# Splitting the first loads of an eight-core transformer kernel and re-cutting its warm-up products

## The edit

The weights are loaded in two transfers of 128 KB, one for each row chunk, each with a semaphore of its own, and VectorE splits them chunk by chunk. Context chunk 0 is loaded in two halves by token, both from ScalarE's queue; ScalarE's copies and VectorE's remainders go by the same three pieces. The warm-up takes its zeros from a constant that the program's preamble writes, doesn't wait for VectorE, and has 10 products (20 passes). The projection begins with the parts that need only tokens 0 to 255, and has two more zero products (two passes each), one before the wait for the second half and one before the wait for the low parts.

```diff
-WARM_UP, KEEP_WARM = 13, (2, 1)
+WARM_UP, KEEP_WARM = 10, (2, 1)
+BRIDGE_BANK = 1
+CTX_PIECES = [(0, 0, 256), (0, 256, 512), (1, 0, 512)]
...
-        def load_context(eng, c):
-            eng.dma_start(RAW[:, 0, c * S:(c + 1) * S], ctx_in[:, c * S:(c + 1) * S]).then_inc(ctx_ld[c], 16)
+        def load_context(eng, n):
+            c, a, b = CTX_PIECES[n]
+            eng.dma_start(RAW[:, 0, c * S + a:c * S + b], ctx_in[:, c * S + a:c * S + b]).then_inc(ctx_ld[n], 16)
...
-                sp.dma_start(RAW[:, 1, 0:512], wa_in).then_inc(raw_ld[1], 16)
-                load_context(sp, 1)
+                for c in range(CC):
+                    sp.dma_start(RAW[:, 1, c * 256:(c + 1) * 256], wa_in[:, c * 256:(c + 1) * 256]).then_inc(wa_ld[c], 16)
+                load_context(sp, 2)
                 sp.dma_start(COLS[:, :], cols_in).then_inc(cols_ld, 16)
                 sp.wait_ge(ctx_ld[0], 16)
+                sp.wait_ge(wa_ld[0], 16)
...
                 load_context(act, 0)
-                for c in range(CC):
-                    act.wait_ge(ctx_ld[c], 16)
-                    nc.scalar.activation(CTh[:, c, :], RAW[:, 0, c * S:(c + 1) * S], ACT.Copy).then_inc(ctx_hi, 1)
+                load_context(act, 1)
+                for n, (c, a, b) in enumerate(CTX_PIECES):
+                    act.wait_ge(ctx_ld[n], 16)
+                    nc.scalar.activation(CTh[:, c, a:b], RAW[:, 0, c * S + a:c * S + b], ACT.Copy).then_inc(ctx_hi, 1)
...
-                nc.vector.memset(ZEROS, 0.0).then_inc(zeros, 1)
-                dve.wait_ge(raw_ld[1], 16)
-                nc.vector.tensor_copy(WAh.rearrange("p c n -> p (c n)"), RAW[:, 1, 0:512]).then_inc(wa_hi, 1)
-                dve.wait_ge(wa_hi, 1)
-                nc.vector.tensor_tensor(WAl.rearrange("p c n -> p (c n)"), RAW[:, 1, 0:512],
-                                        f32(WAh.rearrange("p c n -> p (c n)")), ALU.subtract).then_inc(wa_lo, 1)
                 for c in range(CC):
-                    dve.wait_ge(ctx_hi, c + 1)
-                    nc.vector.tensor_tensor(CTl[:, c, :], RAW[:, 0, c * S:(c + 1) * S], f32(CTh[:, c, :]),
+                    dve.wait_ge(wa_ld[c], 16)
+                    nc.vector.tensor_copy(WAh[:, c, :], RAW[:, 1, c * 256:(c + 1) * 256]).then_inc(wa_hi, 1)
+                for c in range(CC):
+                    dve.wait_ge(wa_hi, c + 1)
+                    nc.vector.tensor_tensor(WAl[:, c, :], RAW[:, 1, c * 256:(c + 1) * 256], f32(WAh[:, c, :]),
+                                            ALU.subtract).then_inc(wa_lo, 1)
+                for n, (c, a, b) in enumerate(CTX_PIECES):
+                    dve.wait_ge(ctx_hi, n + 1)
+                    nc.vector.tensor_tensor(CTl[:, c, a:b], RAW[:, 0, c * S + a:c * S + b], f32(CTh[:, c, a:b]),
                                             ALU.subtract).then_inc(ctx_lo, 1)
...
-                pe.wait_ge(zeros, 1)
-                keep_warm(WARM_UP, 0, ZEROS)
+                zeros = nc.const_aps.tensor(0.0, [P, P], F32)
+                keep_warm(WARM_UP, BRIDGE_BANK, zeros)
                 pe.wait_ge(setup, 4)
...
                 pe.wait_ge(wa_hi, 1)
                 pe.wait_ge(ctx_hi, 1)
-                for part in range(3):
-                    project(part, WAh, CTh, 0)
+                project(1, WAh, CTh, 0)
+                project(0, WAh, CTh, 0, slice(0, S // 2))
+                keep_warm(1, BRIDGE_BANK, zeros)
+                pe.wait_ge(ctx_hi, 2)
+                project(0, WAh, CTh, 0, slice(S // 2, S))
+                project(2, WAh, CTh, 0)
                 pe.wait_ge(wa_lo, 1)
                 for part in range(3):
                     project(part, WAl, CTh, 0)
-                pe.wait_ge(ctx_lo, 1)
+                keep_warm(1, BRIDGE_BANK, zeros)
+                pe.wait_ge(ctx_lo, 2)
                 for part in range(2):
                     project(part, WAh, CTl, 0)
-                pe.wait_ge(ctx_hi, 2)
+                pe.wait_ge(wa_hi, 2)
+                pe.wait_ge(ctx_hi, 3)
                 project(0, WAh, CTh, 1)
+                pe.wait_ge(wa_lo, 2)
                 project(0, WAl, CTh, 1)
                 project(1, WAh, CTh, 1)
-                pe.wait_ge(ctx_lo, 2)
+                pe.wait_ge(ctx_lo, 3)
                 project(0, WAh, CTl, 1).then_inc(a_qk_mm, 1)
```

More of the change, by code:

```diff
@@ L238, in values @@
             return v[:, 0], v[:, 1]
-        warm, zeros = sem("warm"), sem("zeros")
+        warm = sem("warm")
         setup, cols_ld, tanh_done, gqk_done, ln_shift = (sem(n) for n in ("setup", "cols_ld", "tanh_done", "gqk_done", "ln_shift"))
@@ L246, in build @@
         first_ld, first_hi, a_k_hi = sem("first_ld"), sem("first_hi"), sem("a_k_hi")
-        ctx_ld = [sem(f"ctx_ld{c}") for c in range(CC)]
+        ctx_ld = [sem(f"ctx_ld{n}") for n in range(len(CTX_PIECES))]
+        wa_ld = [sem(f"wa_ld{c}") for c in range(CC)]
         ctx_hi, ctx_lo, wa_hi, wa_lo = (sem(n) for n in ("ctx_hi", "ctx_lo", "wa_hi", "wa_lo"))
@@ L292, in raw_of @@
             slot = (i + 2) % RAW_SLOTS
-            return slot, (i + 2) // RAW_SLOTS + (slot > 0)
+            return slot, (i + 2) // RAW_SLOTS + (slot == 2)
         def parts(tile):
@@ L539, in build @@
         SIL = WORK[:, 0:512]
-        ZEROS = WORK[:, 0:P]
         Hh, Hl = (QH[:, k, :].rearrange("p (i n) -> p i n", i=IC) for k in range(2))
@@ L588, in _ @@
             def _(sp):
-                sp.dma_start(RAW[:, 1, 0:512], wa_in).then_inc(raw_ld[1], 16)
-                load_context(sp, 1)
+                for c in range(CC):
+                    sp.dma_start(RAW[:, 1, c * 256:(c + 1) * 256], wa_in[:, c * 256:(c + 1) * 256]).then_inc(wa_ld[c], 16)
+                load_context(sp, 2)
                 sp.dma_start(COLS[:, :], cols_in).then_inc(cols_ld, 16)
                 sp.wait_ge(ctx_ld[0], 16)
+                sp.wait_ge(wa_ld[0], 16)
                 sp.dma_start(RAW[:, raw_of(0)[0], 0:512], tile_source(TILES[0])[:, 0:512]).then_inc(first_ld, 16)
-                sp.wait_ge(ctx_ld[1], 16)
+                for n in range(1, len(CTX_PIECES)):
+                    sp.wait_ge(ctx_ld[n], 16)
                 for i, tile in enumerate(TILES):
@@ L597, in _ @@
                         sp.dma_start(X[:, 0, :], x_in[0:P, :]).then_inc(x_ld[0], 16)
-                        sp.wait_ge(ctx_lo, CC)
+                        sp.wait_ge(ctx_lo, len(CTX_PIECES))
                     if i == 2:
                         sp.dma_start(X[:, 1, :], x_in[P:2 * P, :]).then_inc(x_ld[1], 16)
-                        sp.wait_ge(wa_lo, 1)
+                        sp.wait_ge(wa_lo, CC)
                     if i >= RAW_SLOTS:
@@ L1230, in keep_warm, with project @@
                     for _ in range(products):
-                        nc.tensor.matmul(PS[:, bank, 0:P], source[:, :], source[:, :], start=True, stop=True)
-                pe.wait_ge(zeros, 1)
-                keep_warm(WARM_UP, 0, ZEROS)
+                        nc.tensor.matmul(PS[:, bank, 0:P], source, source, start=True, stop=True)
+                zeros = nc.const_aps.tensor(0.0, [P, P], F32)
+                keep_warm(WARM_UP, BRIDGE_BANK, zeros)
                 pe.wait_ge(setup, 4)
-                def project(part, weights, rows, c):
-                    j, cols, bank = QK_PARTS[part]
+                def project(part, weights, rows, c, cols=None):
+                    j, every, bank = QK_PARTS[part]
+                    cols = cols or every
                     return nc.tensor.matmul(PS[:, bank, cols], weights[:, c, j * P:(j + 1) * P], rows[:, c, cols],
-                                            start=c == 0 and weights is WAh and rows is CTh, stop=c == CC - 1 and rows is CTl)
+                                            start=c == 0 and weights is WAh and rows is CTh and cols.start == every.start,
+                                            stop=c == CC - 1 and rows is CTl)
                 pe.wait_ge(wa_hi, 1)
                 pe.wait_ge(ctx_hi, 1)
-                for part in range(3):
-                    project(part, WAh, CTh, 0)
+                project(1, WAh, CTh, 0)
[4 more added lines that the diff above has]
+                project(2, WAh, CTh, 0)
                 pe.wait_ge(wa_lo, 1)
@@ L1566, in _ @@
                 first_expert_bias()
-                keep_warm(KEEP_WARM[0], O_BANK, IDENT)
+                keep_warm(KEEP_WARM[0], O_BANK, IDENT[:, :])
                 for n in range(2):
                     ln_transpose_half(pe, 0, n)
-                keep_warm(KEEP_WARM[1], O_BANK, IDENT)
+                keep_warm(KEEP_WARM[1], O_BANK, IDENT[:, :])
                 wait_tile(pe, ("w1", 0))
```

## What the kernel has to compute

```python
x = x + tanh(g_xattn[0]) * L0_xattn(layernorm(x), ctx, Wq, bq, Wk, bk)
x = x + tanh(g_ffn[0])   * L0_swiglu(layernorm(x), w_gate_up, w_down)
x = x + tanh(g_xattn[1]) * L1_xattn(layernorm(x), ctx, Wq, Wk, Wv, Wo, gq, gk)   # 16 heads
x = x + tanh(g_ffn[1])   * L1_moe(layernorm(x), ...)                            # top 2 of 8, and a shared expert

# L0_xattn starts with the part that matters here, the projections of the context
query = einsum('bnc,dc->bnd', ctx, Wq) + bq      # 512 tokens, 256 -> 128
key   = einsum('bnc,dc->bnd', ctx, Wk) + bk
attention = softmax(einsum('bnd,bmd->bnm', query, key))
```

## The kernel as it stood

| what | value |
| --- | --- |
| time, median of 3 runs | 317.87 us (317.76 to 317.9) |
| the profiled execution's own time | 315.69 us |
| its span | 314.0 us (the eight cores: 313.0, 313.9, 313.0, 313.8, 314.0, 314.0, 313.8, 313.3) |
| TensorE busy | 308.8 us (98% of the span), 97% of the chain that ended last |
| VectorE, ScalarE, GpSimd busy | 230.3, 215.0, 150.7 us |
| first loads, issue to landing | context chunk 0 5.3 us, weights 5.1 us |

### One profiled run, no edit

One profiled execution on the slowest core, in us unless ns is written; L12 is line 12 of the kernel. 1 busy time (PEld: TensorE's weight loads), 2 busy tenths in 40 slices (PEclk: granted clock), 3 DMA queues, 4 the chain that ended last, 5 costly groups with the idle time before them and its releaser, 6 DMA issues.

```text
span 314.0 us, 5442 instructions; the slowest of 8 cores (313.0 to 314.0 us)
## 1 busy us (share of the span) xinstructions
PE 308.8 (98%) x1989; PEld 278.6 (89%) x1989; DVE 230.3 (73%) x412; ACT 215.0 (68%) x374; POOL 150.7 (48%) x113
## 2 busy tenths in 40 slices
PE   7999999999999999999999999999999999999996
PEld 6888899989989989888999999999988899998995
DVE  2798678755654645878988888999898568897654
ACT  3586786775875764768878686897776656947640
POOL 1347793196198297491545362453334543353500
PEclk9999999999999999999999999999999999999999
DMA  3833426836636527323222313123200516464601
GB/s 122 246 101 103 135 72 198 211 109 182 176 83 191 189 74 219 115 80 123 68 76 69 134 29 108 67 70 134 69 0 1 175 46 192 153 229 150 230 38 67
DMA packets 11456, 37.92 MB, mean 121 GB/s; under 512 B 1547, under 2 KB 1803, under 8 KB 11430
## 3 DMA queue, kind: packets, MB, share of 16 engines
q1 hardware_dynamic: 11286, 37.32, 38.5%
q10 hardware_dynamic: 144, 0.26, 0.3%
HBM read 37.05 MB, written 0.52 MB: 120 GB/s over the span
## 4 chain that ended last, share of the span: by engine, by line
PE 97%; DMA 2%; DVE 0%; ACT 0%; issue 0%
PE PS L153 18%; PE PS L155 18%; PE PS L154 18%; PE PS L414 14%; PE PS L1423 5%; PE PS L1449 2%; PE PS L1413 2%; PE PS L1409 2%; PE PS L1450 2%; PE PS L1452 2%; PE PS L1410 2%; PE PS L474 2%; PE PS L1328 2%; DMA RAW<-ctx_t 2%; PE PS L1398 1%; PE PS L1268 1%
## 5 line engine op out<-in xcount | busy, mean ns | idle before, releaser
L329 POOL TENSOR_TENSOR W_lo<-RAW,W_hi 128x1024 fp32r<-128x1024 f32 x34 | 82.0, 2416 | 65.4 <-ACT W_hi L319 63.9
L319 ACT ACTIVATE W_hi<-RAW 128x1024 fp32r<-128x1024 f32 x64 | 67.8, 1061 | 17.4 <-DMA RAW<-wd 10.2
L153 PE MATMUL PS<-XTh,W_hi 128*128 128x256 f32 x200 | 56.9, 284 | 0.0
L155 PE MATMUL PS<-XTh,W_lo 128*128 128x256 f32 x200 | 56.6, 283 | 0.0
L154 PE MATMUL PS<-XTl,W_hi 128*128 128x256 f32 x200 | 56.6, 283 | 0.0
L329 DVE TENSOR_TENSOR W_lo<-RAW,W_hi 128x1024 fp32r<-128x1024 f32 x30 | 39.9, 1335 | 15.7 <-ACT W_hi L319 15.3
L154 PEld LDWEIGHTS PS<-XTl,W_hi 128*128 128x128 f32 x200 | 38.3, 192 | 0.6
L153 PEld LDWEIGHTS PS<-XTh,W_hi 128*128 128x128 f32 x200 | 38.3, 192 | 0.6
L155 PEld LDWEIGHTS PS<-XTh,W_lo 128*128 128x128 f32 x200 | 38.3, 192 | 0.0
L414 PE MATMUL PS<-W_hi,CTX_OR_PROBS 128*128 128x512 f32 x120 | 32.7, 395 | 0.0
L526 POOL TENSOR_TENSOR RK<-SSK,NHALF 128x4 f32<-128x4 f32 x16 | 20.2, 1264 | 23.8 <-DVE SSK L511 23.8
(11 more groups left out here) (199 smaller groups left out, 800.8 us busy)
## 6 DMA issues: line engine op xcount, KB each, us to landing
RAW<-wb SPq DMA_DIRECT2D x24, 512.0 KB, 4.1
RAW<-wd SPq DMA_DIRECT2D x20, 512.0 KB, 4.3
RAW<-wc SPq DMA_DIRECT2D x16, 512.0 KB, 4.0
RAW<-wkv SPq DMA_DIRECT2D x7, 512.0 KB, 5.3
RAW<-wkv SPq DMA_DIRECT2D x2, 256.0 KB, 2.9
X<-x SPq DMA_DIRECT2D x2, 256.0 KB, 5.5
RAW<-ctx_t ACTq DMA_DIRECT2D x1, 256.0 KB, 5.3
RAW<-wa SPq DMA_DIRECT2D x1, 256.0 KB, 5.1
```

The costliest lines, as they stand in the source:

```text
L153: nc.tensor.matmul(out, a_hi, b_hi, start=first, stop=False)
L155: return nc.tensor.matmul(out, a_lo, b_hi, start=False, stop=last)
L319: nc.scalar.activation(parts(TILES[i])[0], RAW[:, slot, :], ACT.Copy).then_inc(w_hi, 1)
L329: ops.tensor_tensor(lo, RAW[:, raw_of(i)[0], :], f32(hi), ALU.subtract).then_inc(w_lo[LO_ON_VECTOR[i]], 1)
```

## Timing with the edit

The edit hardly moved the run time (+0.13%).

The kernel after takes 318.21 us (median of 21 runs), the kernel before 317.75 us on the same chip in as many runs: a ratio of 1.0013 (95% interval 1.0007 to 1.0019), 0.46 us slower. The profiled execution took 318.54 us at a span of 316.8 us. Runs in which a die was disturbed, as happens under either kernel, are left out of the ratios and of the counts of runs in the table of the experiments, and stay in the medians, which they move by at most 0.2 us. In each of the 19 others of the kernel after, the time is 1.7 to 1.8 us more than the longest span.

The account below looks back on a forecast made before the run. TensorE, busy 98% of the span, was taken as the bound, so earlier first work should reach the end. For the slowest core the terms summed to about -0.25 us, 317.87 to 317.6 us, with a range of 316.8 to 318.5 us.

Parts of the forecast that it names:

- half-size pieces let core 4 begin 0.3 to 0.9 us earlier: Projection start on core 4: TensorE idled 1.08 us awaiting context chunk 0; half-size pieces should start it 0.3 to 0.9 us earlier.
- the late cores gain 0 to 0.5 us less one issue slot: Cores bound by context chunk 1's undivided load, such as core 5: gain 0 to 0.5 us, less one issue slot.
- issue slot: Context chunk 1's load is issued behind one more weight load: estimated 0.4 us, part of which the transfer itself hides.
- the early cores win 0.5 to 1 us: Cores limited by the warm-up, such as core 0: six zero passes fewer free TensorE about 1.1 us earlier, winning 0.5 to 1 us.
- VectorE's part doesn't shrink: VectorE's two context remainders, 1.29 us before, still end on chunk 1, and the products feeding the keys wait for them.
- The rival, TensorE at half speed through the projection: After 20 passes and a gap, projection products run at half speed: some 1.5 us more, 319.2 us; slower by over 0.2%: 0.16.

## Afterwards

### Why the prediction was wrong

It said: no change that can be told, 317.6 us; measured were 318.21 us, which lies in the stated range and within 0.2% of before, but clearly on the slower side: the forecast had the wrong sign, and that the time still fell into the range says nothing for its sum. With the whole change on another chip the loss was 0.75 us (ratio 1.0027, interval 1.0013 to 1.0042).

**The main cause.** The division lets the load behind the projection's go out too early. SyncE issues the first half of layer 1's value weights (256 KB) as soon as context chunk 0 has arrived; with the change it waits only for the first half of that chunk and the first weight chunk, and issues at 4.04 us on the mean instead of 5.34. It goes out while the last pieces of the context are still under way, and they land later: ScalarE starts its last context copy at 6.86 to 7.08 us on the mean in the two traces of the change instead of 6.14 to 6.41, and the latest start of the energies is 0.4 to 0.5 us later. Holding that one issue until all five pieces had landed, with the rest of the change kept, brought the last copy to 6.19 us, the latest energies to 9.77 us (10.02 in a trace of before, 10.50 to 10.54 with the change) and the time to 315.76 us beside 315.84 us for the kernel before (ratio 1.0001, interval 0.9991 to 1.0010). The change with and without the hold ran on different chips, each beside the kernel before; in all four traces with the same divided loads and no hold the last copy was later than with it (6.52 to 7.08 us).

**A second cause, of 0.28 us.** In every core of every traced kernel that loads context chunk 0 in halves, TensorE pauses for 0.28 us once, at 126 to 130 us, before a weight load for which the trace names no wait; in the four traces with that chunk loaded whole no core does. One of these four differs from a kernel with the pause only in that chunk's load. So from the start of the energies to the end of the span the slowest core takes 303.8 to 303.9 us without the pause and 304.1 to 304.4 us with it. Of the 0.75 us on the other chip about 0.5 us are the late energies and about 0.25 us this. Holding the next load doesn't take the pause away; it gains 0.7 us at the energies, which makes up for both. Why the pause comes with the halves is open.

**The step that half-size pieces let core 4 begin 0.3 to 0.9 us earlier.** The first product came 2.0 us earlier there (4.90 for 6.90 us), more than forecast, and it was worth nothing, because the energies wait for products of chunk 1, which is the last piece to land. The term should have been taken at the last piece.

**The step that the late cores gain 0 to 0.5 us less one issue slot, with about -0.25 us for the slowest.** This is the step that failed. The issue slot was priced at 0.4 us, but the sum of -0.25 us is what comes out with the slot at nothing (the middle of 0 to 0.5 us); with it the sum would have been +0.15 us. And what the earlier first landings set free was left out altogether. The trace of before had a hint: on core 5, whose next load went out earliest (4.63 us), chunk 1 was copied latest (7.2 us). The slowest core measured 0.4 to 0.5 us later at the energies, and 0.7 us later at the end of the span where no core was held back by the clock.

**The step that the early cores win 0.5 to 1 us.** This missed too. Core 0 lost 0.53 us (energies at 9.61 for 9.08 us). The warm-up did end sooner, but the second half of chunk 0, issued 0.44 us behind the first, landed at 5.87 us, where the whole chunk had been copied from 4.9 us on. A core that isn't bound by a load becomes bound by one when the loads are late.

**The step that VectorE's part doesn't shrink.** Right: its context remainders take 0.75 and 0.69 us on core 4, where they took 1.29 us. But the chain of a late core (core 3) runs through ScalarE's copy of chunk 1 and the products behind it, not through them.

**The rival, TensorE at half speed through the projection.** It is real but rarely struck the change as it was made: in 1 of 8 runs a core's span was over 315.2 us, as with a slow core. The counts that follow go by the same mark. Its price was forecast well: where it struck the traced run with the shorter warm-up alone, 14 products took 4.22 us instead of 2.60. With the shorter warm-up alone it struck in 4 of 5 runs (1.34 us above before), with whole loads and the rest of the change in 6 of 11, with the weights alone loaded whole in 5 of 6 (2.42 us above), without the bridging products in 6 of 8 (1.44 us above). So the bridging products guard against it, which the prediction didn't see. The divided loads seem to as well, and would then be at once what costs the time and what makes the shorter warm-up bearable; the counts are small for that.

**The clock of 0.81.** In the first traces the span grew by 2.8 us, most of it from a stretch at a granted clock of 0.81 in the kernel after, from 17 to 22 us on one die and to 33 us on the other. The measured difference doesn't need it. The change run again on another chip had a mean granted clock of 1.000 on all cores in the profiled execution and is still 0.75 us slower. And the timed runs of before beside the after (317.75 us, less the 1.7 us between time and span) should have had spans of 316.0 us, 2 us more than its profiled execution. That these runs had the stretch as well is inferred from their times alone. The Trainium skill, page "TensorE: Matmul & The Clock Gate", section "Seeing it yourself", tells of a peak-current limit that takes a die to 13/16 (0.81) once three cores run dense matmuls, and holds it while the load lasts. The level agrees with this trace; the rest doesn't: it ended after 5 and 15 us under a full load, and on the three chips of the later runs no traced kernel had it with eight busy cores.

What stays open: why the load issued third on SyncE's queue takes 4 to 6 us to land where the first takes 3 to 4, and still 3.7 to 5.2 us when the next load is held; where the pause of 0.28 us comes from; and how long a stretch at 0.81, if any, each timed run beside the first comparison had.

### What to carry to other kernels

When a load is cut in pieces, look at every wait that stood on the whole: a wait that now falls on the first piece may let out the next load ahead of the pieces still under way. Judge a finer first load by when its last piece lands and by what starts then, and hold back transfers that nobody needs yet (here the held one was used at about 11 us). A warm-up is cut only together with a guard for the core whose data are late; of eight cores the worst one counts, so look at all of them and at more than one run.

### What the runs showed of the hardware

- Bytes of a load that is still under way can be delayed by one issued 2 to 3 us behind it, even on the same queue. The Trainium skill, page "DMA: Bandwidth & Descriptors", section "Issuing engines are not separate DMA queues", says that all loads run on the same 16 DMA engines and interleave, whoever starts them. The runs agree: with the next load issued at 4.0 and 4.8 us on the mean (the whole change on two chips) the last context copy started at 6.86 and 7.08 us, with it held to 6.3 us (on a third) at 6.19 us.
- After 20 zero passes (3.9 to 4.6 us) and a wait, the projection ran at half speed on some cores and at full speed on others of the same execution: 4.22 us on one core and 2.60 us on five, for the same 14 products. In one such trace the granted clock was 1.00 throughout although the spacing of the products had doubled; in others it was 0.50. The spacing is the surer sign.
- From the start of the energies to the end of the span takes 303.8 to 303.9 us on the slowest core of the traces without the pause and 304.1 to 304.4 us with it, where there is no stretch at 0.81, while the energies start anywhere from 9.7 to 12.7 us: time lost in the first 10 us is not caught up by a TensorE that is busy to the end.
- A change in the loads of the first 8 us can bring a pause of 0.28 us on TensorE at 126 to 130 us, on all eight cores and in every trace of the kernel, for which the trace names no wait.
